# Cross-attention on one core: moving one residual add and a few query matmuls between steps

**Profile.** One profiled execution on the slowest core, in us unless ns is written; L12 is line 12 of the kernel. 1 busy time (PEld: TensorE's weight loads), 2 busy tenths in 40 slices (PEclk: granted clock), 3 DMA queues, 4 the chain that ended last, 5 costly groups with the idle time before them and its releaser, 6 DMA issues.

```text
span 595.6 us, 12084 instructions
## 1 busy us (share of the span) xinstructions
PE 554.7 (93%) x4529; PEld 369.3 (62%) x4529; DVE 369.3 (62%) x767; ACT 426.5 (72%) x1317; POOL 203.7 (34%) x244
## 2 busy tenths in 40 slices
PE   3779599897999999999899999999999999999897
PEld 2768477654776568755676567755776577644443
DVE  6678764676674785568574785568665782178311
ACT  2347958677865987689666987689766986689850
POOL 3789721087005900464005900473015700030000
PEclk9888789999999999999999999999999999999999
DMA  8986928369422992279622991289533962131103
GB/s 309 409 168 157 190 48 173 94 152 248 97 73 47 202 259 65 73 130 229 140 82 54 216 252 44 72 139 240 119 91 100 207 140 74 36 89 51 60 2 106
DMA packets 122634, 80.90 MB, mean 136 GB/s; under 512 B 102000, under 2 KB 103568, under 8 KB 122576
## 3 DMA queue, kind: packets, MB, share of 16 engines
q1 hardware_dynamic: 119120, 73.84, 52.2%
q0 software_dynamic: 3456, 6.30, 5.7%
HBM read 34.61 MB, written 8.39 MB: 72 GB/s over the span
## 4 chain that ended last, share of the span: by engine, by line
PE 63%; SPq 9%; POOL 7%; DVE 7%; ACT 6%; DMA 4%; issue 4%; POOLq 0%
PE mm L511 19%; PE mm L557 14%; PE pv L619 10%; PE score L607 9%; PE score L583 6%; SPq L223 6%; ACT score L726 4%; DVE nmax L896 2%; PE mm L536 2%; PE score L536 2%; POOL probs L394 2%; POOL probs L391 1%; DMA ctx_sb<-in_ctx 1%; DMA x_nat<-in_x 1%; DMA zT<-z_nat 1%
## 5 line engine op out<-in xcount | busy, mean ns | idle before, releaser
L726 ACT ACTIVATE score<-score,nmax 128x256 f32<-128x256 f32 x512 | 231.7, 474 | 33.4 <-DVE nmax L896 32.8
L896 DVE TENSOR_REDUCE nmax<-score 128x2 f32<-128x512 f32 x256 | 164.1, 685 | 56.4 <-PE score L583 55.5
L511 PE MATMUL mm<-zT,wqT 128*128 128x256 f16 x1536 | 187.4, 276 | 3.7 <-DMA zT<-z_nat 3.7
L748 ACT ACTIVATE probs<-score 128x1024 f32<-128x1024 f32 x128 | 123.9, 1021 | 75.1 <-PE score L607 74.0
L511 PEld LDWEIGHTS mm<-zT,wqT 128*128 128x128 f16 x1536 | 151.1, 99 | 27.8 <-DMA zT<-z_nat 4.2
L557 PE MATMUL mm<-woT,aT 128*128 128x512 f16 x672 | 161.5, 379 | 0.0
L726 ACT ACTIVATION_READ_ACCUMULATOR score<-score,nmax 128x1 f32 x512 | 118.4, 232 | 0.0
L557 PEld LDWEIGHTS mm<-woT,aT 128*128 128x128 f16 x672 | 65.3, 97 | 58.5
L583 PE MATMUL score<-k_stack,q_stack 97*128 97x256 f16 x512 | 79.1, 277 | 10.6 <-DMA q_stack<-qT 4.7
L362 POOL CAST z_nat<-x_nat 128x1024 f16<-128x1024 f32 x12 | 13.4, 1120 | 217.9 <-DVE x_nat L887 217.9
L933 DVE TENSOR_TENSOR aT<-pv,aT 128x256 f16<-128x256 f32 x64 | 26.9, 423 | 92.1 <-ACT aT L756 91.4
(11 more groups left out here) (89 smaller groups left out, 388.3 us busy)
## 6 DMA issues: line engine op xcount, KB each, us to landing
ctx_sb<-in_ctx SPq DMA_DIRECT2D x8, 1024.0 KB, 5.9
res<-in_x SPq DMA_DIRECT2D x32, 256.0 KB, 3.3
out<-o_buf SPq DMA_DIRECT2D x32, 256.0 KB, 2.9
x_nat<-in_x SPq DMA_DIRECT2D x6, 1024.0 KB, 6.3
q_stack<-qT SPq DMA_DIRECT2D x84, 64.0 KB, 2.0
q_stack<-qT POOLq DMA_DIRECT2D x84, 64.0 KB, 7.4
woT<-in_L_xattn_Wq SPq DMA_DIRECT2D x8, 512.0 KB, 13.1
probs<-in_L_xattn_Wout SPq DMA_DIRECT2D x8, 512.0 KB, 10.6
```

The lines of the kernel that those rows point to most:

```text
L511: last = pe.matmul(mm[i % 2][:, m2 * S:(m2 + 1) * S], wqT[:, wp, k, m * P:(m + 1) * P], zT[:, zp, k, :], start=(v2 == 0), stop=(v2 == KT * ...
L726: last = act.activation(score[n % 2][:, j, :], score[n % 2][:, j, :], ACT.Exp, bias=nmax[:, st, h, j, gl:gl + 1], accum_out=sums[:, st, h, ...
L748: act.activation(probs[:, g % 2, tt], score[n % 2][:], ACT.Exp).then_inc(exp_done, 1)
L896: dve.tensor_reduce(nmax[:, st, h, at, gl], score[n % 2][:, at, :], AX.X, ALU.max, negate=True).then_inc(max_done, 1)
```

**Old kernel.**

| | before |
|---|---|
| median of 3 runs | 600.68 us |
| profiled execution, its own time | 597.41 us |
| its span | 595.6 us |
| PE / ACT / DVE / POOL busy | 93% / 72% / 62% / 34% |
| chain that ended last, PE share | 63% |
| mean granted clock of PE | 0.983 |

**Computes.**

```python
x = (hidden - mu) * rsqrt(var + eps) * gamma + beta
Q = split_heads(x @ Wq.T);  K = split_heads(ctx);  V = split_heads(ctx)
scores = einsum('bhsd,bhtd->bhst', Q, K) * HEAD_DIM ** -0.5   # masked
attn = einsum('bhst,bhtd->bhsd', softmax(scores), V)
return hidden + merge_heads(attn) @ Wout.T
```

**Change tried.** The first of the four residual adds of a batch moves from behind the maxima of step 5 to behind those of step 6. The query matmuls that are done by the start of steps 14 and 15 and by the end of step 15 become 0, 14 and 28, from 4, 22 and 38. What is left up to 60 runs between step 15 and the first transposed scores: 32 matmuls in place of 22.

```diff
             O_ALL, Q_ALL = 4 * O_MM, 4 * Q_MM
             O_AT = [min(7 * n, O_ALL) for n in range(STEPS + 1)]
-            Q_AT_STEP = [0] * 14 + [4, 22, 38]
+            Q_AT_STEP = [0] * 14 + [0, 14, 28]
             Q_AT = [60 + 16 * g for g in range(G)] + [182, Q_ALL]
...
-            O_ADDS, O_ADDS_LAST = (5, 8, 11, 14), (5, 9, 13)
+            O_ADDS, O_ADDS_LAST = (6, 8, 11, 14), (5, 9, 13)
```

**After the run.** Change in run time: +0.68%.

| | before | after |
|---|---|---|
| median | 600.26 us (15 runs) | 603.47 us (15 runs) |
| ratio, 95% interval | | 1.0068 [1.0041, 1.0096], so 4.1 us [2.5, 5.8] |
| profiled execution, its own time | 597.41 us | 606.12 us |
| its span | 595.6 us | 604.2 us |
| PE / ACT / DVE busy | 93% / 72% / 62% | 92% / 71% / 61% |

The kernel became slower, by half of what was forecast.

What follows compares the result with a forecast made beforehand. TensorE was taken to bound the stage of row sums from the second batch on. Two stalls, 1.75 us in each of six batches, made 10.5 us; less 2.4 us absorbed, net about 8 us: 608.5 us, range 603 to 612.5.

Steps and rivals of the forecast that it cites:

- The direction: Whole kernel: slower, 608.5 us; chance of slower by over 1% 0.62, within 1% 0.32, faster by over 1% 0.06.
- both mechanisms: First stage: TensorE stalls 0.85 us at step 6 for the add and idles 0.9 us before step 15's scores, in six batches.
- how much is absorbed: Before the transposed scores, the wait for the l_rows transfer takes up 2.4 us of the 10.5 us loss.
- the prediction's 3.4 us in three waits: Before the transposed scores: TensorE's waits for the l_rows transfer, 3.4 us in three batches, of which 2.4 us were counted.
- The strongest counter-case of the prediction: l_rows transfers close behind TensorE in other batches too, so both stalls vanish in waits coming anyway: 601 us; no own chance.

**Why the prediction was wrong in size.**

**Main cause of the outcome, stated outright.** The change makes TensorE, which bounds the kernel, stand still twice in each of six batches: 0.86 us where an output matmul waits for the residual add that frees its buffer, and 0.87 us where the scores of step 15 wait for ScalarE because eight matmuls that filled that time now run behind it. An unhindered first stage grows from 34.90 to 36.63 us. A stage here is the first half of a batch, 16 steps from the first scores to the first transposed scores; unhindered means that no late transfer lengthens it, and batches count from 0. The loss is 10.4 us in six batches, and 4.1 us [2.5, 5.8] were measured (5.7 us [3.6, 7.8] in a second set of runs), because part of it falls into waits for transfers that were there anyway: 3.5 to 4.4 us by the stages of two traces of the kernel before. That is not all that is missing: 1.9 to 2.8 us of the first comparison stay unexplained.

**The direction and both mechanisms: right.** The prediction said that the add would stall TensorE by 0.85 us in step 6; the stage lengths show 0.86 us. It said that the removed matmuls would leave 0.9 us idle ahead of step 15; that wait grew from 0.18 to 1.05 us. It said that the two matmuls taken from step 15 cost nothing; with the query matmuls moved alone the stage grew by 0.87 us, eight matmuls' worth and not ten. Each stall was traced alone as well: the add alone cost 1.1 us [-0.8, 3.1], the query matmuls alone 3.2 us [1.3, 5.0].

**The step that failed: how much is absorbed.** The prediction counted 2.4 us of absorption, all of it at the transfer of the log-sum rows in front of the second stage, and said of the stall in step 6 that nothing before it was idle to take it up. Nothing before it was, but a wait behind it did. Two things were missed.

- Batch 1 has an idle of 3.27 us in front of the scores of step 8, two steps behind the stall, which the profile marks "issue" (in the very trace that the prediction was read from). It is the wait for the query stack: GpSimd's last transfer starts at 134.4 us and takes up to 7.3 us to land, and the scores start at 141.80. With the add moved alone, this idle fell to 2.22 us and batch 1 took 38.65 us, as before (38.84 and 38.54). So one of the six add stalls was free, 0.86 us, and all four traces with the add moved have a wait of 1.9 to 2.3 us left behind it in batch 1. In one of two traces of the kernel before, batch 5 has such an idle of 0.9 us as well: the last transfer there starts at 394.1 us and they take up to 10.5 us to land, and the scores start at 404.67.
- The waits in batches 3 to 5 were sized by one trace. In two traces of the kernel before, those stages are 3.1 and 4.1 us longer in sum than unhindered ones, in different places (2.2, 0.0 and 0.9 us; 1.35, 0.4 and 2.3 us). Of 1.73 us in each, the absorbed part is 1.73 + 0 + 0.89 = 2.6 us by the first trace and 1.35 + 0.40 + 1.73 = 3.5 us by the second. Of the prediction's 3.4 us in three waits one is in the last batch (0.8 us), which the change does not touch, and it stays in the changed kernel. The 2.4 us that the prediction counted are about what the other two can take up (1.75 and 0.6), so for the one trace it had the term was nearly right; that one trace stood for all executions was the error.

With the idle in batch 1 and the spread of the waits put in, the sum is 10.4 - 0.9 - 2.6 = 6.9 us by the first trace and 10.4 - 0.9 - 3.5 = 6.0 us by the second, where 8.1 us were forecast. The interval of the second set of runs holds these; that of the first ends at 5.8 us, just under them. The traces bear the sum out: over batches 2 to 6 it has 6.0 or 5.1 us, and the first stages of the two traces after are 4.8 to 7.0 us longer there than those of the two before.

**That the absorption is real was tested.** With the transfer of the log-sum rows issued earlier, the waits for it vanish, all of batches 2, 3, 4 and 6 take 34.9 us, and the kernel is 2.5 us faster (ratio 0.9958 [0.9916, 1.0000]). On that kernel the change costs 6.4 us by the medians and 8.2 us by the ratios, more than the 4.1 and 5.7 us on the kernel before, though the times scatter too much to prove that difference by themselves.

**What stays open.** The first comparison is 2 to 3 us under the sum of 6.0 to 6.9 us. The eight traces differ by 3.0 us in when batch 1 starts (119.27 to 122.23 us; 120.18 and 119.89 with the change, 122.23 and 121.06 without, though batch 0 goes by tables that the change leaves alone), as much as the missing part. Medians of 15 runs average over much of that, so it is a candidate and not shown. A second candidate is the clock: the mean granted clock of the executions is 0.983 in both sets of the kernel before (25 and 18 executions) and 0.985 and 0.984 in the two sets with the change (16 and 9). By an estimate from these, 0.001 to 0.002 of 600 us, that is 0.6 to 1.2 us in favour of the changed kernel; why it should be so no run shows. The strongest counter-case of the prediction, that both stalls would vanish in waits that come anyway, was half true: by the traces 3.5 to 4.4 of 10.4 us did.

**In two traces the clock added a loss of its own.** In both traces of the changed kernel, but in none of the kernel before, the granted clock in batch 1 was 0.66 to 0.67 over 5 us (a mixture of the levels of 2.4 and 1.2 GHz) after TensorE had idled 0.7 us in step 6 and 1.9 to 2.3 us in front of step 8; from step 8 to the end of the stage that made 21.8 us where 20.1 us were taken at full clock. The Trainium skill, "TensorE: Matmul & The Clock Gate", section "What's actually happening", says that "the default state is throttled, and activity releases the throttle". In the three traces where the clock fell in batch 1 it fell behind idle time, and so far they agree: to 0.66 and 0.67 here, and to 0.50 behind an idle of 3.9 us in the kernel with the early transfer alone. Idle time of this size is not enough for it to fall: the kernel with the early transfer and the change, and the one with the add alone, idled in the same two places (0.7 us, then 1.9 and 2.2 us) and kept 1.00. So this loss is not a sure cost of the change, and the sum above leaves it out; where it comes, the sum is 1.7 us larger, and what stays open with it. The mean granted clocks of the executions, given above, show no loss of this kind.

**What to carry to other kernels.**

Where the engine that bounds a kernel runs filler work between waits, every filler moved behind a wait whose end does not move costs its own duration (here eight matmuls, 0.87 us), unless a later wait takes it up, and an add that frees a buffer belongs far enough ahead of the matmul that needs it (here one step earlier, which saves 0.86 us a batch). Price such a stall batch by batch: compare each batch's stage with an unhindered one, and count a stall as free where the same engine waits further on for something that the stall does not delay. An idle marked "issue" that recurs at a named point of the program, in front of an instruction with a wait in its code, can be a wait whose releaser the profile missed; time it against the landing of the transfer it waits for before calling it noise. And size such waits from more than one trace: here they were 3.1 us in one and 4.1 us in the other, in different batches.

**What the runs showed that was not expected.**

- A stall can make a stage shorter. In batch 3 the add alone takes the stage from 37.08 or 36.25 us to 35.85 us, the query matmuls alone to 35.77 us, and both to 36.63 and 36.85 us: by these lengths at most 0.3 us of waiting is left in any of the four traces, where 2.2 and 1.35 us were before. Why the wait vanishes beyond what the stall covers was not tried.
- GpSimd's transfers of 64 KB into the query stack took 7.4 us in the median to land over the kernel before, and those of the same size issued from the SyncE queue 2.0 us. They run at other times, so what else is in the air differs too.
- The granted clock fell after two idle pieces of 0.7 and 1.9 to 2.3 us with about 2.3 us of work between them, in two of the four traces that have such a pair, but not after a single idle of 3.27 us in the kernel before.
